# Scores from 32-row matmuls instead of stacked 96-row ones, and a new order of side work in the FFN

**Profiler page.** How to read it: one execution, slowest core, us unless ns; L and a number is a source line. 1 busy time by engine, 2 the same in 40 slices (tenths; PEclk the granted TensorE clock), 3 DMA queues, 4 the chain that set the end, 5 groups by cost and what they waited for, 6 DMA issues and landing times.

```text
span 197.2 us, 3725 instructions; the slowest of 8 cores (193.6 to 197.2 us)
## 1 busy us (share of the span) xinstructions
PE 176.3 (89%) x1352; PEld 117.7 (60%) x1352; DVE 155.0 (79%) x360; ACT 133.7 (68%) x261; POOL 49.6 (25%) x65
## 2 busy tenths in 40 slices
PE   7959898999999997998889999969999799888970
PEld 7953444755444554775775557627989689353640
DVE  2589789978993988988988989998689686992090
ACT  4699798897999466699968668995584696500000
POOL 2024040899002515763588500000000000000000
PEclk9999999999999999999978999987999999999996
DMA  4999805004156777993011056205000000000032
GB/s 103 289 263 378 251 3 213 3 0 150 66 213 148 171 168 159 282 333 130 12 44 55 0 191 239 105 3 216 2 0 3 0 3 3 0 3 0 3 125 94
DMA packets 8582, 21.83 MB, mean 111 GB/s; under 512 B 1008, under 2 KB 4336, under 8 KB 7408
## 3 DMA queue, kind: packets, MB, share of 16 engines
q1 hardware_dynamic: 8416, 21.50, 35.0%
q10 hardware_dynamic: 144, 0.02, 0.1%
HBM read 17.32 MB, written 1.05 MB: 93 GB/s over the span
## 4 chain that ended last, share of the span: by engine, by line
DVE 32%; ACT 23%; PE 20%; DMA 8%; issue 8%; SPq 4%; POOL 2%; ACTq 0%; DVEq 0%; POOLq 0%
DVE kvq_up L1110 5%; DMA raw<-w_k 4%; DMA raw<-w_gate 4%; SPq L334 4%; PE main L434 4%; PE main L564 3%; DVE kd_region L1360 3%; DVE stacks L1107 3%; PE sc_ps L720 3%; ACT gate_region L771 3%; ACT kvq_up L771 2%; PE main L720 2%; ACT att_h L754 2%; ACT stacks L754 2%; PE sc_ps L564 2%
## 5 line engine op out<-in xcount | busy, mean ns | idle before, releaser
L471 PE MATMUL main<-xto_region,kvq_up 128*128 128x512 f16 x84 | 18.4, 379 | 0.0
L564 PE MATMUL main<-pre_v,gate_region 128*128 128x256 f16 x88 | 14.1, 285 | 1.8 <-issue 1.8
L754 ACT ACTIVATE att_h<-kd_region 128x256 f16<-128x256 f32 x22 | 9.0, 410 | 7.4 <-DVE kd_region L1360 7.0
L471 PEld LDWEIGHTS main<-xto_region,kvq_up 128*128 128x128 f16 x84 | 8.2, 100 | 9.4
L564 PE MATMUL main<-pre_v,kvq_up 128*128 128x256 f16 x88 | 13.9, 282 | 0.0
L1411 POOL TENSOR_TENSOR tmp<-kd_region,tmp 128x512 f16<-128x512 f32 x7 | 9.5, 1357 | 15.4 <-DVE xb L1063 8.1
L1110 DVE SCALAR_TENSOR_TENSOR kvq_up<-raw,w_scale,kvq_up 128x2048 f16<-128x2048 f32 (+2 forms) x7 | 12.0, 1728 | 1.7 <-ACT kvq_up L754 1.7
L564 PE MATMUL sc_ps<-pre_v,kvq_up 128*128 128x256 f16 x88 | 13.2, 273 | 0.0
L564 PE MATMUL sc_ps<-pre_v,gate_region 128*128 128x256 f16 x88 | 13.2, 272 | 0.0
L771 ACT ACTIVATE kvq_up<-raw 128x512 bf16<-128x512 f32 (+2 forms) x14 | 11.2, 798 | 1.6 <-DMA raw<-w_k 1.6
L720 PE MATMUL main<-stacks,att_h 128*128 128x512 f16 x44 | 10.0, 379 | 1.8 <-DVE att_h L1352 0.9
(11 more groups left out here) (228 smaller groups left out, 448.6 us busy)
## 6 DMA issues: line engine op xcount, KB each, us to landing
raw<-w_gate SPq DMA_DIRECT2D x2, 1024.0 KB, 6.6
raw<-w_up SPq DMA_DIRECT2D x2, 1024.0 KB, 8.3
stacks<-tmp SPq DMA_DIRECT2D x12, 128.0 KB, 2.3
stacks<-gate_region SPq DMA_DIRECT2D x12, 128.0 KB, 2.3
xa<-x_pre SPq DMA_DIRECT2D x2, 512.0 KB, 7.5
raw<-w_v SPq DMA_DIRECT2D x2, 512.0 KB, 10.7
xb<-x_own SPq DMA_DIRECT2D x1, 1024.0 KB, 14.0
raw<-w_q SPq DMA_DIRECT2D x1, 1024.0 KB, 16.1
```

The source lines that it names most:

```text
L471: last = nc.tensor.matmul(ps[:], weight(m, s, c)[:, g * P:(g + 1) * P], a[w][:, c, :], start=(c == 0 and n == 0), stop=(c == DC - 1 and n ...
L564: last = nc.tensor.matmul(ps[:, i * HALF:(i + 1) * HALF], weight(m, w, c)[:, cc * P:(cc + 1) * P], x2t[part][:, cc, tok], start=(part == 0 ...
L754: copy = lambda dst, src, **k: nc.scalar.activation(dst, src, ACT.Copy, **k)
```

**Old kernel.**

| what | value |
|---|---|
| median of three runs | 198.36 us |
| the profiled execution, its time | 199.06 us |
| its span on the slowest core | 197.2 us (cores 193.6 to 197.2) |
| PE (TensorE matmul) busy | 176.3 us, 89% |
| VectorE (DVE) busy | 155.0 us, 79% |
| ScalarE (ACT) busy | 133.7 us, 68% |
| GpSimd (POOL) busy | 49.6 us, 25% |
| mean granted clock, all cores | 0.973 to 0.993 of full speed |
| the chain that ended last | DVE 32%, ACT 23%, PE 20%, DMA 8%, issue 8%, SyncE's queue 4% |

**Task.**

```python
qkvu = x @ W_qkvu.T ; q, k, v, u = split(qkvu) ; q = silu(q) ; k = silu(k)     # 16 heads of 32
qk  = einsum('bhmd,bhsd->bhms', qi, ki) * diag_decay                           # the scores
out = einsum('bhms,bhse->bhme', qk, vi) + einsum(qi * q_decay, kv)             # kv is the running state
kv  = block_decay * kv + einsum('bhsd,bhse->bhde', ki * k_decay, vi)
o   = o * rsqrt(mean(o * o) + 1e-6) ; x = x + (u * o) @ W_out.T
g   = silu(ln(x) @ gate_w.T * gate_s) * (ln(x) @ up_w.T * up_s)                # 1408 wide
x   = x + (g @ down_w.T) * down_s
```

**Change tried.** Scores: the stacks and their 24 DMAs go. `q_parts` and `k_parts` get places of their own, and a head's three passes are separate matmuls of 32 rows, each at the row position of its head; `scores(0)` is asked for one block earlier. ScalarE's order around the first scores changes, and VectorE's too.

The last gate's reciprocal root moves from VectorE to GpSimd. The split of the last gate's transposes moves from FFN step 1 to step 0 (on VectorE ahead of the steps), `low("up1")` from step 1 to ahead of the steps, and `gate_up_scales(2)` from ahead of the steps to step 3. The looks at down1 and down2 move from VectorE to ScalarE. The last decision has the general code first and the exact code in the branch.

```diff
-GT_AT, WO_AT, RES_AT, X2_AT = 2, 3, 3, 6
-GT_SPLIT_AT = 1
+GT_AT, WO_AT, RES_AT, X2_AT = 1, 3, 3, 6
+GT_SPLIT_AT = 0
...
-FFN_SQUARES = {0: ("down0",), 3: ("down2",), 8: ("down1",)}
-FFN_HIGHS = {2: ("gate2",), 3: ("up2",), 13: ("down0",), 15: ("down1",), 17: ("down2",)}
+FFN_SQUARES = {3: ("down0",), 7: ("down2",), 8: ("down1",)}
+FFN_HIGHS = {6: ("gate2",), 9: ("up2",), 13: ("down0",), 15: ("down1",), 17: ("down2",)}
...
-LOOK_AT, LOOK_READ_AT = {13: 2, 20: 3}, {3: 1, 14: 2, 19: 3}
-FFN_LOWS = {1: ("up1",), 7: ("gate2",), 9: ("up2",), 15: ("down0",)}
-ACT_LOOKS = ("gate0", "up0", "gate1", "up1")
-ACT_LOOKS_AT = {0: "gate1", 3: "up1"}
+LOOK_AT, LOOK_READ_AT = {14: 2, 20: 3}, {2: 1, 15: 2, 19: 3}
+FFN_LOWS = {8: ("gate2",), 11: ("up2",), 15: ("down0",)}
+ACT_LOOKS = ("gate0", "up0", "gate1", "up1", "down1", "down2")
+ACT_LOOKS_AT = {0: "gate1", 1: "up1"}
...
@@ SyncE
-            sp.wait_ge(pe["stp"], 1)
-            stack(k_parts, k_stack, (0, 1, 0), k_stacked, k_lo)
-            stack(q_parts, q_stack, (0, 0, 1), q_stacked, q_lo)
             load("gate1")
             load("up1")
...
@@ TensorE, scores(c)
-                for h in range(H):
-                    g, j = divmod(h, HPG)
-                    last = nc.tensor.matmul(score[j][:, g * C:(g + 1) * C], k_stack[0:3 * DH, h, tile(c)],
-                                            q_stack[0:3 * DH, h, tile(c)], start=True, stop=True, skip_group_check=True)
+                for g in range(HG):
+                    for s, w in TERMS:
+                        for j in range(HPG):
+                            rows = slice(j * DH, (j + 1) * DH)
+                            last = nc.tensor.matmul(score[j][:, g * C:(g + 1) * C], k_parts[s][rows, g, tile(c)], q_parts[w][rows, g, tile(c)],
+                                                    start=(g == 0 and (s, w) == TERMS[0]), stop=(s, w) == TERMS[-1], skip_group_check=True,
+                                                    tile_position=(j * DH, 0))
...
@@ TensorE, either_way
-                with te.If(some == 0):
-                    exact()
+                first, second = (exact, general) if i < len(LOOKS) - 1 else (general, exact)
+                with te.If(some == 0 if first is exact else some != 0):
+                    first()
...
                 with te.Else():
-                    general()
+                    second()
...
             token_major("vo", xto, 2, "v")
+            scores(0)
             weights_ready(te, "u")
             token_major("u", xto, 0, "u")
             k_transposes(2)
-            scores(0)
...
@@ ScalarE
-            act.wait_ge(k_stacked, STACK_DMAS)
             kd_high(NT)
             v_high("vo", v_own, 1, NT + 1)
             kd_high(NT + 1)
             v_high("vo", v_own, 2, NT + 2)
+            p_high(0, 0)
+            p_high(0, 1)
             u_out(0)
             kd_high(NT + 2)
-            p_high(0, 0)
-            p_high(0, 1)
             v_high("vo", v_own, 3, NT + 3)
-
-            act.wait_ge(q_stacked, STACK_DMAS)
...
             hidden_high(2 * FC - 1)
+            look("down1")
+            look("down2")
...
@@ VectorE, ahead of the FFN steps
+            residual(2)
+            gated(3)
             low("gate1")
-            in_turn(gates(3), gate_up_scales(2))
-            gated(3)
-            residual(2)
+            x_low("gt", gt, 3, g_hi, 3, 1.0, bank_of["gt", 3])
+            low("up1")
...
                 if k == RES_AT:
                     residual(3)
-                    in_turn(layer_norm(x2, xn2, 2, 2, xn2_ready, True))
+                    in_turn(layer_norm(x2, xn2, 2, 2, xn2_ready, True), gate_up_scales(2))
...
             low("down1")
-            look("down1")
             low("down2")
             read_look(4)
-            look("down2")
             read_look(5)
...
@@ GpSimd, after the loop over chunks
+            gates(NT - 1)
```

More of the change, by code:

```diff
@@ L180, in build_program @@
         tmp = sb("tmp", [DC * TOK])
-        stacks = sb("stacks", [H * TOK])
+        stacks = sb("stacks", [3 * PIECE])
         att_h = sb("att_h", [FC * TOK])
@@ L197, in build_program @@
         v_own, x2t = parts(pre_v, 0, [NT, D]), parts(pre_v, 0, [DC, TOK])
[L198 to L201, removed]
+        kd, gt = parts(tmp, 0, [NT, D]), parts(tmp, 0, [DC, TOK])
+        v_pre, q_parts, k_parts = parts(stacks, 0, [NT, D]), parts(stacks, PIECE, [HG, TOK]), parts(stacks, 2 * PIECE, [HG, TOK])
         k_t, q_t = xa, xb
@@ L261, in build_program @@
         own_loaded = [sem(f"{p}_loaded") for p in OWN_RAW]
-        k_stacked, q_stacked, stored = sem("k_stacked"), sem("q_stacked"), sem("stored")
+        stored = sem("stored")
         ones_ready, tables_ready, mask_done = sem("ones_ready"), sem("tables_ready"), sem("mask_done")
@@ L277, in build_program @@
         silu_done, h_hi, h_lo, final = sem("silu_done"), sem("h_hi"), sem("h_lo"), sem("final")
-        STACK_DMAS = 3 * HPG * 16
         def tile(t):
@@ L327, in rows @@
                 return x[t0 * C:(t0 + n) * C, :].rearrange("(t p) f -> p t f", p=P)
[L329 to L335, removed]
             sp.dma_start(xa[:, 0:2, :], rows(x_pre, 0, 2)).then_inc(xp_loaded[0], 16)
@@ L496, in scores @@
                 if c == 0:
-                    te.wait_ge(k_stacked, STACK_DMAS)
-                    te.wait_ge(q_stacked, STACK_DMAS)
+                    te.wait_ge(k_lo, HG)
+                    te.wait_ge(q_lo, HG)
                     te.wait_ge(state_ready, 1)
@@ L796, in look @@
                     act.wait_ge(act_looked, ACT_LOOKS.index(p))
-                nc.scalar.activation(junk[:], flat[p][1].bitcast(I32), ACT.Abs, accum_out=low_max[:, i, n:n + 1]).then_inc(act_looked, 1)
+                nc.scalar.activation(junk[:, 0:PIECES[PIECE_NO[p]][3] * D // 2], flat[p][1].bitcast(I32), ACT.Abs,
+                                     accum_out=low_max[:, i, n:n + 1]).then_inc(act_looked, 1)
             def x_high(kind, dst, t, done, scale, ps):
@@ L906, in _ @@
             act.wait_ge(pe["xp"], NT)
-            act.wait_ge(pe["stp"], 1)
             for g in range(HG):
@@ L991, in _ @@
                                      scale=sc_gate[:, c:c + 1]).then_inc(silu_done, 1)
+                if k == GT_SPLIT_AT:
+                    x_high("gt", gt, 3, g_hi, 1.0, bank_of["gt", 3])
                 if k in ACT_LOOKS_AT:
                     look(ACT_LOOKS_AT[k])
-                if k == GT_SPLIT_AT:
-                    x_high("gt", gt, 3, g_hi, 1.0, bank_of["gt", 3])
                 if k >= 1:
@@ L1187, in kv_add @@
                 last.then_inc(freed["st"], 1)
[L1189 to L1195, removed]
             def gated(c):
@@ L1313, in _ @@
             v_low("vo", v_own, 2, NT + 2)
-            kd_own_made(2)
             weigh(0, 0)
             weigh(0, 1)
+            kd_own_made(2)
             p_low(0, 0)
@@ L1367, in _ @@
                     hidden_low(k - 1)
-                if k == GT_SPLIT_AT:
-                    x_low("gt", gt, 3, g_hi, 3, 1.0, bank_of["gt", 3])
                 if k == RES_AT:
                     residual(3)
-                    in_turn(layer_norm(x2, xn2, 2, 2, xn2_ready, True))
+                    in_turn(layer_norm(x2, xn2, 2, 2, xn2_ready, True), gate_up_scales(2))
                 if k == X2_AT:
```

**Outcome.** Change in run time: +3.2%.

The changed kernel takes 204.41 us (median of four runs, 203.78 to 206.53) against 198.44 us before: a ratio of 1.0319, 95% interval 1.0269 to 1.0369. It is slower by about 6 us.

The account below looks back on a forecast made before the run. The prediction took PE (TensorE), busy for 89% of the span, as the engine with least room. Its terms -1.4 +1.2 -2.5 -0.8 = -3.5 us took 198.36 us to 194.9 us, range 192.0 to 198.6.

Parts of the forecast that it names:

- the idle time ahead of the first scores: Ahead of the first score group: dropping the 24 copies removes about 1.4 us of idle PE.
- the cost of the narrow matmuls: Scores: 48 matmuls of 32 rows replace 16 of 96, about 0.3 us more per group, 1.2 us for four.
- the first FFN steps: Start of the FFN: 1.5 us of wait for up1's look and 1 us of low clock come back.
- the last decisions: Decision for down1: its look on ScalarE runs beside down2's low, gaining about 0.8 us; swapped last decision costs next to nothing.
- The overlap that the prediction expected: Scores: neighbouring narrow matmuls in different row groups and banks overlap, coming at nearly 28 ns each.
- its rival of 3.2 us per group: Scores: without overlap, 48 matmuls at 66 ns take 3.2 us instead of 1.05; about 202 us; chance of slower 0.13.
- the two FFN terms: First FFN steps, -2.5 us, and last decisions at the end of the FFN, -0.8 us.

**Why the prediction was wrong.**

**The main cause, a step that the prediction put at nothing.** Its sum had four terms: the idle time ahead of the first scores, the cost of the narrow matmuls, the first FFN steps and the last decisions. It had none for the third decision, the flag that chooses the code of the FFN steps 16 to 21. The kernel got slower because VectorE reads the look behind that flag one step later, at step 15 instead of 14, and gets up2 and its look ready later too. TensorE idled 5.3 us before step 16 instead of 1.2 us, and ran 5.9 us behind that at the granted clock's low level, which cost 2.8 us more. The kernel before with nothing but that read moved to step 15 took 202.73 us against 198.37 us; the changed kernel with the read moved back took 200.23 us instead of 204.41; with the split of gate2 and up2 some steps earlier as well it took 198.61 us. A step of delay looks small beside steps of 1.75 us. But in that step VectorE waits for ScalarE's silu, which stands behind the 2.54 us of down0's high part, and the flag stands behind both. The Trainium skill, in "TensorE: Matmul & The Clock Gate", section "Architectural detail: the array is 16× 32×32, not 1× 128×128", calls the queues of ScalarE and VectorE strictly first in, first out; the trace agrees: the 0.15 us of the flag stood behind a multiply that waited 2.04 us.

**The copies of the stacks go, and 1.4 us of idle TensorE with them (-1.4 us).** The idle time went where it stood and came back within 20 us as longer waits. The load of gate1 did go out sooner, at 57.9 instead of 76.4 us, and gained nothing that the time shows. With the narrow scores alone, no copies and every order as before, the kernel took 198.72 us against 198.37, a ratio of 1.0049 (1.0007 to 1.0091): no gain. The step that failed is to read TensorE's idle time as time of the end. The likely reason, read from the chain of waits and not tested, is that the chunks wait for VectorE (busy for 10.8 of the 12 us from 78 to 90 us in the kernel before) and ScalarE, which had as much to do as before.

**The narrow matmuls cost 0.3 us more per group, 1.2 us in all (+1.2 us).** They cost less than the wide ones: 48 in 0.78 us from first start to the start of what follows, against 0.89 us for the 16 wide ones, about 0.4 us less over four groups. The overlap that the prediction expected is there, and its rival of 3.2 us per group is not. What was off is the pace: it took 28 ns per matmul from 128-row matmuls of 32 columns, a figure of busy time (1.36 us over 48); those started 25 ns apart, and the 32-row ones 16 ns.

**The new order around the first scores**, which the prediction left out of its sum but for asking for the scores earlier, cost time. ScalarE's copy of the first u product, which frees the bank that the first product with the running state needs, was put behind the first two high parts of the weighed scores; TensorE idled 2.4 us there, on all eight cores. With ScalarE's and VectorE's old order put back, on top of the earlier gate2 and up2, the kernel took 196.32 us against 197.63 (ratio 0.9934), where with the new order in place the ratio had been 1.002.

**A wait of 1.5 us and 1 us of low clock go in the first FFN steps (-2.5 us).** The mechanism was right, the size somewhat high: from the first step to step 12 the kernel needed 28.3 instead of 30.0 us. The trace shows the wait for up1's look and the low clock behind it gone; no run took this part of the change alone.

**The looks at the last weights move to ScalarE (-0.8 us).** Right, and low: from the first down product to the last addition 22.2 instead of 23.4 us, so 1.3 us, of which 1.1 us are the two waits at the decision for down1 (0.64 instead of 0.91 us, none instead of 0.83). At the swapped last decision TensorE has no wait, and had none before.

So the two FFN terms came out at about -1.8 and -1.3 us, as against -2.5 and -0.8. What sank the forecast is 7.2 us in a stretch that it didn't look at, and 1.5 us up to the first FFN step where it expected a gain; with the old order around the first scores that step started at 117.8 us instead of 120.4.

**What to carry to other kernels.**

A decision that an engine must have before it can go on is a deadline. When side work is moved over steps, ask for each flag what stands ahead of it in the writer's order, and what that in turn waits for; one long instruction of a third engine is enough. Don't count an idle stretch of the busiest engine as gained before you know what the work behind it waits for: here 1.3 of 1.35 us came back a little later in other places. Before work is moved ahead in one engine's order, look for what that work waits for, and what the items it passes would have released.

**What the runs showed of the hardware.**

The 32-row matmuls started 0.78 us / 48 = 16 ns apart, where 128-row matmuls of 32 columns start 1.2 us / 48 = 25 ns apart. Twelve groups of four in 0.78 us are 65 ns a group; the 96-row matmuls of 128 columns that they replace started 0.89 us / 16 = 56 ns apart. Four narrow ones, in four row groups and four banks, took little more than one wide one. The Trainium skill says in "TensorE: Matmul & The Clock Gate", section "Part 3: Packing small matmuls — row/col tiling", that matmuls at different tile positions of the array run concurrently; the trace agrees. The same page of the Trainium skill, section "Wait — 56ns, not 53.3ns?", puts a floor of about 25 ns between starts however small the matmul; that fits the 25 ns of the 32-column ones, but the row-tiled ones here went to 16 ns, and the measurement decides.

TensorE's first matmul behind the third flag started 1.18 us after VectorE began to write the flag, on the slowest core of each of four kernels (156.48 to 157.66 us, 158.22 to 159.40, 158.80 to 159.98, 161.67 to 162.85). In the kernel before, VectorE wrote the flag just as TensorE ran out of work (its last group ended at 156.4 us), and TensorE still idled 1.2 us.

At the third flag the clock fell to its low level behind idle stretches of PE of 5.3 and 4.1 us on all eight cores, and behind one of 2.5 us on six of the eight; it stayed at 1.00 behind those of 1.2 and 1.8 us. Behind the 2.4 us ahead of the first product with the running state it fell on six of the eight cores of the changed kernel (granted clock 0.87 from 79 to 92 us) and stayed at 1.00 on two. The length of the gap alone doesn't decide it: in the kernel before, the clock fell on six of the eight cores behind the gap of 1.6 to 1.8 us at up1's look (0.88 from 128 to 142 us). Such a gap costs more than its idle time: the 5.3 us were followed by 2.8 us lost at the low level, the 2.5 us by 1.5 us (four groups of four matmuls in 3.28 instead of 1.75 us).
